# In each slot of TensorE's program, the summing products come ahead of the slot's other work

## The chip, the cores and the metric

One core of one Trainium2 chip runs the kernel. The metric is the device time of one execution in microseconds (us). All data are 32-bit floats.

## What is computed

A state-space mixer and a mixture of experts, each with a layer norm and a residual. The change touches the mixer alone. The reference of it, cut:

```python
proj = jnp.einsum('blh,he->bel', input_states, W_in)
hidden, gate = jnp.split(proj, 2, axis=1)
hidden = jax.nn.silu(conv(hidden) + conv_bias[None, :, None])      # 4 taps along l
dt, Bm, Cm = jnp.split(jnp.einsum('ble,ed->bld', hs_ble, W_x), [TR, TR + N], axis=-1)
dts = jax.nn.softplus(jnp.einsum('blr,re->ble', dt, W_dt) + b_dt)
dA = jnp.exp(dts[..., None] * A[None, None])
dBu = dts[..., None] * Bm[:, :, None, :] * hs_ble[..., None]
def step(state, inp):
    a, bu, c = inp
    state = a * state + bu
    y = jnp.einsum('ben,bn->be', state.astype(dtype), c)
    return (state, y)
y = (scan_out + hidden * D[None, :, None]) * jax.nn.silu(gate)
return jnp.einsum('bel,eh->blh', y, W_out)
```

There are 4096 tokens (4 sequences of 1024), 1024 channels, 16 states for each channel, and model width 512. `conv` stands for the depthwise convolution of the reference.

## The kernel before

**Tiling.** The tokens are cut into 8 chunks of 512, numbered 0 to 7 here; a chunk with an odd number is the second half of its sequence, and its scans start from kept states. The 1024 channels are 8 units of 128 partitions (`e`), and the 16 states are 8 groups of 2 (`g`). One unit and one group make a slot, so a chunk has 64 slots, s = 8e + g. While the slots of one chunk (`now`) run, the next chunk (`ready`) is normed, projected and convolved, and the chunk before (`done`) gets its output projection, its norms and its routing. Each engine has its own program, written out by hand slot after slot, and the engines meet through semaphores alone. `run_slots` rolls chunks 1 to 6 into a loop of two chunks a turn.

**One slot, engine by engine.** GpSimd (POOL) makes the input term (`input_term`, L497) in one of four buffers of `h_buf`; it first waits until TensorE has summed the group four slots back. ScalarE (ACT) makes the decays (`decay`, L698) in PSUM; VectorE (DVE) scans (L1066). The product with C is made by VectorE in the same slot (L1077), or, for the groups listed in `POOL_GROUPS`, by GpSimd two slots later (L507, after the input term of that slot). TensorE then adds the two states of the group into `y_p` with two identity matmuls (`sum_states`, L881). In a unit's first group, `sum_states` begins with `skip_term` (L874), which waits for VectorE's product of the unit before with its gate (`gate_y`, L1083); that one stands in VectorE's slot g = 1, behind the scans of that slot.

**Units' groups on GpSimd.** `POOL_GROUPS = [(0, 2, 4)] + [(0, 2, 4, 5)] * 5 + [(1, 4)] * 2`: a "POOL group" below is a slot with such a g.

**TensorE's other work in a slot** (`slot` of the tensor block, from L965 on), by tables of slot numbers at the head of the file:

- `project_dt` (L868) of the next unit at g = 2 and of the next chunk at s = 58; ScalarE's `softplus` waits for it three slots later.
- `ln1_transpose` (L808) at 4, 7, 7, 10.
- `project` (L821), two halves in the slots `PROJECT` = 12, 17, ..., 47 and the next one. It waits for VectorE's convolution (L1044, L1049) of the unit before it, which stands at the end of VectorE's slot of the same number. ScalarE's `last_tap` (L633) waits for it.
- `project_gate` (L834), two halves from `GATE` = 35, 38, 42, 45, 49, 52, 56, 59; ScalarE's `silu_gate` (L651) waits for it four slots later and must be done before the next one.
- `times_dt` (L845) at 52, 53, 56, and `times_bc` (L858) at 54 and 55. ScalarE copies their results (L663 at 59, L657 at 58) ahead of the decays that follow on its queue.
- `project_out` (L895) of `done`, three parts at g = 3, 4, 5 of units 0 to 3; VectorE's statistics (`finish_stats`, L1092) wait for the last part at s = 7, 15, 23, 31.
- `xf_transpose` (L908), `gate_logits` (L914), and at s = 47 `count_positions` (L927, L930), for which VectorE's routing (L1187) waits at s = 49. GpSimd's scatters (L533, two in each slot from 52 to 55, one in each of 56 to 63) wait for the routing's last step at VectorE's slot 50.

A 32-bit matmul of 512 columns appears in the trace as two records.

Of the kernel before, what the change touches and what calls it, by code (L numbers as in the profile page):

```python
# [138 lines left out]
def mixer(nc, keep_w, keep_slot, ident, minus_half, x, wpack, w_x, wgate, params, w_dt, w_out, gate_t, bias_bc,  # L139
          xe_d, x1_d, xft_d, bc_d):  # L140

    with ExitStack() as ctx:
# [140 lines left out]
        def wait_c_product(eng, ch, e, g):  # L283
            dve, pool = c_count(ch, e, g)
            if g in POOL_GROUPS[e]:
                eng.wait_ge(g_cp, pool)
            else:
                eng.wait_ge(v_cp, dve)
# [505 lines left out]
        def _(pe):  # L794
# [44 lines left out]
            def times_dt(ch, e):  # L839
                pe.wait_ge(a_hs, ch.unit(e + 1))  # L840
                if e == 0:

                    pe.wait_ge(s_wx, 16)
                    pe.wait_ge(v_conv, conv_all(ch, ET - 1))
                mm = nc.tensor.matmul(hid_p[:], wx_sb[:, e, 0:TR], hs_of(ch, e), start=(e == 0), stop=(e == ET - 1))  # L845
                if e == ET - 1:
                    mm.then_inc(t_dt, 1)
# [23 lines left out]
            def skip_term(ch, e):  # L871

                pe.wait_ge(v_y, ch.unit(e))
                nc.tensor.matmul(y_p[:], skip[:, e, :], hs_of(ch, e), start=True, stop=False)  # L874

            def sum_states(ch, e, g):
                if g == 0:
                    skip_term(ch, e)
                wait_c_product(pe, ch, e, g)
                for k in range(GN):  # L880
                    mm = nc.tensor.matmul(y_p[:], ident[:], h_buf[:, g % RING, k, :], start=False,  # L881
                                          stop=(g == NG - 1 and k == GN - 1))
                mm.then_inc(t_sum, 1)
# [65 lines left out]
            def slot(now, ready, done):  # L949
                if now is None and ready is not None:  # L950
                    for j in range(TT):
                        ln1_transpose(now, ready, j)
                    for e in range(ET):
                        for half in range(2):
                            project(ready, e, half)
                        for half in range(2):
                            project_gate(ready, e, half)
                    for e in range(ET):
                        times_dt(ready, e)
                    for e in range(ET):  # L960
                        times_bc(now, ready, e)
                    pe.wait_ge(s_wdt, 16)
                    project_dt(ready, 0, a_bc, 1)

                    pe.wait_ge(s_const, 48)  # L965
                    pe.wait_ge(g_setup, 11 + ET)
                    return
                if now is None:
                    for j in range(TT + 1):
                        if j < TT:  # L970
                            project_out(done, j, (0, ET))
                        if j > 0:
                            xf_transpose(now, done, j - 1)
                            gate_logits(done, j - 1)
                    count_positions(now, done)
                    return
                for s in range(SLOTS):
                    e, g = divmod(s, NG)
                    if e + 1 < ET and g == DT_OF_UNIT[0]:
                        dt_of_unit(now, ready, done, e)  # L980
                    if ready is not None:
                        for j in range(TT):
                            if s == LN1_TURN[j]:
                                ln1_transpose(now, ready, j)
                        for q in range(ET):
                            for half in range(2):
                                if s == PROJECT[q] + half:
                                    project(ready, q, half)
                                if s == GATE[q] + half:
                                    project_gate(ready, q, half)  # L990
                        for q in TIMES_DT.get(s, ()):
                            times_dt(ready, q)
                        for q in TIMES_BC.get(s, ()):
                            times_bc(now, ready, q)
                        if s == DT_OF_NEXT[0]:
                            project_dt(ready, 0, a_bc, ready.at(1, 1))
                    if done is not None:
                        if e < TT and g in OUT_PARTS:
                            project_out(done, e, OUT_PARTS[g])
                        if 1 <= e <= TT and g == 6:  # L1000
                            xf_transpose(now, done, e - 1)
                        if 2 <= e <= TT + 1 and g == 0:
                            gate_logits(done, e - 2)
                        if (e, g) == POSITIONS:
                            count_positions(now, done)
                    sum_states(now, e, g)

            run_slots(pe, slot)


# [716 lines left out]
```

## Time and profile before

| | |
|---|---|
| three runs | 3357.23, 3357.36, 3368.91 us; median 3357.36 |
| the profiled execution's own time | 3365.48 us |
| its span | 3363.8 us |
| share of the span busy | PE 83%, DVE 75%, POOL 65%, ACT 42%, PEld (weight loads) 38% |
| mixer, first to last slot | about 99 to 2557 us; the rest is loading ahead of it, its last norms, and the experts |
| first input term of chunks 3, 4, 5 | 1028.0, 1326.6, 1648.3 us |

The profiled execution lies 8.1 us above the median. A row of a timeline gives the start, the length, the engine, the line, the operation, what it writes and reads, how often it follows itself, and in brackets how long its engine had been idle and who ended that. A matmul's end is modelled: the next one starts before it.

### The profile page before, as it was taken

To read this page: it belongs to the slowest core of one execution; us is meant where nothing else is said; L and a number is where in the kernel's file an instruction comes from. 1 tells how busy PE (TensorE), PEld (TensorE's weight loads), DVE (VectorE), ACT (ScalarE), POOL (GpSimd) and SP (SyncE) were. 2 spreads that over 40 slices of the span, in tenths; PEclk is the share of its full clock that TensorE was granted. 3 is DMA by queue.
4 is the path that set the end of the run, shared out by engine and by line. 5 is a ranking of instruction groups with operands and counts; after the bars stand their busy time and mean duration, and the time that the engine had idled before them with its cause. 6 is when DMAs were issued, how large, how long until landed. Compare 5 with 4: busy or idle time off the path is not lost. (4 is left out here: it accounts for less than half of the span.)

```text
span 3363.8 us, 29230 instructions
## 1 busy us (share of the span) xinstructions
PE 2788.3 (83%) x6880; PEld 1277.9 (38%) x6880; DVE 2520.1 (75%) x3006; ACT 1419.3 (42%) x2181; POOL 2178.2 (65%) x1359
## 2 busy tenths in 40 slices
PE   8577889788787988887888888788756599899998
PEld 3123344333333433333333333333323466444443
DVE  2599899889988988999899789989895222244445
ACT  3355656455544655554556455554422122100000
POOL 0587789688668968976898698679964200233433
PEclk9789999889888989988999899998878799999999
DMA  3412401131022114010311121121001488622221
GB/s 110 163 69 72 176 23 46 49 137 41 29 74 89 42 33 142 23 37 27 128 35 38 46 98 38 32 91 43 25 4 38 158 273 270 240 85 72 74 64 55
DMA packets 117444, 276.57 MB, mean 82 GB/s; under 512 B 22080, under 2 KB 22336, under 8 KB 112800
## 3 DMA queue, kind: packets, MB, share of 16 engines
q1 hardware_dynamic: 83872, 218.45, 19.4%
q0 software_dynamic: 25088, 39.59, 3.4%
q10 hardware_dynamic: 8320, 16.78, 1.3%
q8 instruction: 50, 0.82, 0.1%
q14 instruction: 114, 0.93, 0.1%
HBM read 226.28 MB, written 92.80 MB: 95 GB/s over the span
## 5 line engine op out<-in xcount | busy, mean ns | idle before, releaser
L497 POOL TENSOR_TENSOR h_buf<-dtu,b_bc 128x1024 f32<-128x1024 f32 x512 | 1207.1, 2365 | 239.8 <-PE y_p L881 226.1
L881 PE MATMUL y_p<-h_buf,ident 128*128 128x512 f32 x2048 | 1069.2, 656 | 233.3 <-POOL h_buf L507 205.3
L698 ACT ACTIVATE a_p<-dts,par 128x512 f32<-128x512 f32 x1024 | 669.6, 682 | 791.3 <-DVE h_buf L1077 541.0
L881 PEld LDWEIGHTS y_p<-h_buf,ident 128*128 128x128 f32 x2048 | 410.8, 208 | 813.5 <-issue 457.1
L507 POOL TENSOR_TENSOR h_buf<-h_buf,c_bc 128x1024 f32<-128x1024 f32 x216 | 512.6, 2373 | 91.4 <-ACT state L680 49.0
L1066 DVE TENSOR_TENSOR_SCAN a_p<-a_p,state,h_buf 128x512 f32<-128x512 f32 x296 | 363.8, 1274 | 42.4 <-POOL h_buf L497 34.6
L821 PE MATMUL hid_p<-xnt,wp 128*128 128x512 f32 x512 | 276.4, 670 | 116.6 <-DVE hs L1049 96.3
L1066 DVE TENSOR_TENSOR_SCAN a_p<-a_p,h_buf 128x512 f32<-128x512 f32 x296 | 345.8, 1213 | 34.2 <-POOL h_buf L497 28.2
L1077 DVE TENSOR_TENSOR h_buf<-a_p,c_bc 128x1024 f32<-128x1024 f32 x296 | 360.5, 1218 | 4.2
L1066 DVE TENSOR_TENSOR_SCAN h_buf<-a_p,state,h_buf 128x512 f32<-128x512 f32 x216 | 264.1, 1267 | 39.5 <-POOL h_buf L497 29.3
L1066 DVE TENSOR_TENSOR_SCAN h_buf<-a_p,h_buf 128x512 f32<-128x512 f32 x216 | 251.0, 1207 | 33.4 <-POOL h_buf L497 26.9
L834 PE MATMUL out_p<-xnt,wg 128*128 128x512 f32 x512 | 253.6, 622 | 23.9 <-ACT gy L651 23.9
L1583 PE MATMUL bank_p<-xfc,sup 128*128 128x512 f32 x512 | 226.0, 596 | 11.3 <-DMA xfc<-xft_scratch 11.3
L1595 PE MATMUL bank_p<-sdown,hsh 128*128 128x512 f32 x512 | 224.3, 592 | 0.0
L821 PEld LDWEIGHTS hid_p<-xnt,wp 128*128 128x128 f32 x512 | 105.0, 213 | 271.6 <-issue 152.3
L895 PE MATMUL out_p<-wout_sb,gy 128*128 128x512 f32 x448 | 207.6, 596 | 0.0
L1616 ACT ACTIVATE relu_s<-bank_p 128x512 f32<-128x512 f32 x64 | 38.3, 598 | 386.8 <-PE bank_p L1583 386.8
L487 POOL TENSOR_TENSOR dtu<-dts,hs 128x512 f32<-128x512 f32 x64 | 81.7, 1276 | 155.8 <-DVE dts L1056 155.8
L1044 DVE SCALAR_TENSOR_TENSOR hs<-hid_p,par,hs 128x511 f32<-128x511 f32 (+2 forms) x192 | 142.7, 743 | 50.2 <-ACT tail L639 45.7
L533 POOL DMA_INDIRECT xe_scratch<-xf,slot_now x128 | 128.5, 1004 | 77.9 <-issue 56.4
L1550 POOL DMA_INDIRECT rows<-ye_scratch,slots x128 | 133.1, 1040 | 70.4 <-issue 39.0
L1364 POOL DMA_DIRECT2D ye_scratch<-yo x32 | 23.0, 719 | 239.3 <-DVE yo L1449 224.3
(152 smaller groups left out, 3196.2 us busy)
## 6 DMA issues: line engine op xcount, KB each, us to landing
b_bc<-bc_scratch SPq DMA_DIRECT2D x64, 512.0 KB, 7.8
c_bc<-bc_scratch SPq DMA_DIRECT2D x64, 512.0 KB, 7.9
we<-in_wexp SPq DMA_DIRECT2D x32, 1024.0 KB, 7.0
wp<-in_wpack SPq DMA_DIRECT2D x66, 256.0 KB, 2.7
wg<-in_wgate SPq DMA_DIRECT2D x64, 256.0 KB, 2.7
xe_scratch<-xf ACTq DMA_DIRECT2D x8, 2048.0 KB, 7.6
xe<-xe_scratch SPq DMA_DIRECT2D x32, 512.0 KB, 3.8
ye_scratch<-yo POOLq DMA_DIRECT2D x32, 512.0 KB, 7.3
```

Source lines behind the costliest of these rows:

```text
L497: nc.gpsimd.tensor_tensor(h_buf[:, g % RING], dtu[:, e % 2, :].unsqueeze(1).to_broadcast((P, GN, CH)), b_bc[:, g * GN:(g + 1) * GN, :], AL ...
L507: nc.gpsimd.tensor_tensor(h_buf[:, g % RING], h_buf[:, g % RING], c_bc[:, g * GN:(g + 1) * GN, :], ALU.mult).then_inc(g_cp, 1)
L698: nc.scalar.activation(bank_of(g, k), dts[:, e % 2, :], ACT.Exp, scale=a_neg[:, e, n:n + 1]).then_inc(a_exp, 1)
L821: mm = nc.tensor.matmul(hid_p[:], wp[:, e % 2, k * P:(k + 1) * P], xnt[:, k, :], start=(k == 0), stop=(k == KH - 1))
L834: mm = nc.tensor.matmul(out_p[:], wg[:, e % 2, k * P:(k + 1) * P], xnt[:, k, :], start=(k == 0), stop=(k == KH - 1))
L881: mm = nc.tensor.matmul(y_p[:], ident[:], h_buf[:, g % RING, k, :], start=False, stop=(g == NG - 1 and k == GN - 1))
L895: mm = nc.tensor.matmul(out_bank(ch, j), gy[:, ch.half, k, j * P:(j + 1) * P], wout_sb[:, k, :], start=(k == 0), stop=(k == ET - 1))
L1044: V.scalar_tensor_tensor(into[:, s:], hid_p[:, 0:CH - s], tap, into[:, s:], op0=ALU.mult, op1=ALU.add).then_inc(v_conv, 1)
L1066: V.tensor_tensor_scan(h if g in POOL_GROUPS[e] else bank_of(g, k), bank_of(g, k), h, state[:, e, n:n + 1] if ch.half else 0.0, ALU.mult, ...
L1077: V.tensor_tensor(h_buf[:, g % RING], a_p[:, (g % BANKS) * GN:(g % BANKS + 1) * GN, :], c_bc[:, g * GN:(g + 1) * GN, :], ALU.mult).then_in ...
L1583: mm = nc.tensor.matmul(up_p[m % 4][:].rearrange("p (i t) -> p i t", i=TT), sup[:, k, m * P:(m + 1) * P], xfc[:, ch.half, :, k * P:(k + 1) ...
L1595: mm = nc.tensor.matmul(down_p[j][:], hsh[:, ch.half, m, j * P:(j + 1) * P], sdown[:, m, :], start=(m == 0), stop=(m == KHS - 1))
```

## The change

`sum_states` of a slot, with its `skip_term`, moves from the end of TensorE's slot to its beginning. Nothing else moves; the instructions of the other engines and queues are the same, in the same order.

```diff
@@ -976,6 +976,7 @@
                     return
                 for s in range(SLOTS):
                     e, g = divmod(s, NG)
+                    sum_states(now, e, g)
                     if e + 1 < ET and g == DT_OF_UNIT[0]:
                         dt_of_unit(now, ready, done, e)
                     if ready is not None:
@@ -1003,7 +1004,6 @@
                             gate_logits(done, e - 2)
                         if (e, g) == POSITIONS:
                             count_positions(now, done)
-                    sum_states(now, e, g)
 
             run_slots(pe, slot)
```

TensorE's program at slots 46 to 48 of an odd chunk, before. (`REGISTER_ALU` at L286 or L288 works out the count that the sum behind it waits for, and marks where a sum begins; `out_p<-xnt,wg` is the gate projection, `hid_p<-xnt,wp` the projection.)

```order
L834 MATMUL out_p<-xnt,wg 128x512 x2
L288 REGISTER_ALU
L881 MATMUL y_p<-h_buf,ident 128x512 x2
L818 REGISTER_ALU
L819 REGISTER_ALU
L821 MATMUL hid_p<-xnt,wp 128x512 x2
L920 ISA
...
L930 MATMUL misc_p<-chosen,ones 128x32 x4
L288 REGISTER_ALU
L881 MATMUL y_p<-h_buf,ident 128x512 x2
L821 MATMUL hid_p<-xnt,wp 128x512 x2
L874 MATMUL y_p<-hs,skip 128x512
```

The same place now:

```order
L834 MATMUL out_p<-xnt,wg 128x512 x2
L288 REGISTER_ALU
L881 MATMUL y_p<-h_buf,ident 128x512 x2
L818 REGISTER_ALU
L819 REGISTER_ALU
L821 MATMUL hid_p<-xnt,wp 128x512 x2
L920 ISA
...
L930 MATMUL misc_p<-chosen,ones 128x32 x4
L874 MATMUL y_p<-hs,skip 128x512
L288 REGISTER_ALU
L881 MATMUL y_p<-h_buf,ident 128x512 x2
L821 MATMUL hid_p<-xnt,wp 128x512 x2
```

The rows look alike because the pattern repeats, but the sum ahead of the first projection half was that of slot 46 and is now that of slot 47. Behind the counting stood the sum of slot 47; now the skip term and the sum of slot 48 stand there, and the second projection half comes after them.

TensorE's program at slots 55 to 57, before (`hid_p<-hs,wx_sb` is the product with dt's weights, `misc_p<-hs,wx_sb` that with B's and C's):

```order
L858 MATMUL misc_p<-hs,wx_sb 32x512
L288 REGISTER_ALU
L881 MATMUL y_p<-h_buf,ident 128x512 x2
L834 MATMUL out_p<-xnt,wg 128x512 x2
L845 MATMUL hid_p<-hs,wx_sb 128x512 x3
L874 MATMUL y_p<-hs,skip 128x512
L288 REGISTER_ALU
L881 MATMUL y_p<-h_buf,ident 128x512 x2
```

And now:

```order
L858 MATMUL misc_p<-hs,wx_sb 32x512
L874 MATMUL y_p<-hs,skip 128x512
L288 REGISTER_ALU
L881 MATMUL y_p<-h_buf,ident 128x512 x2
L834 MATMUL out_p<-xnt,wg 128x512 x2
L845 MATMUL hid_p<-hs,wx_sb 128x512 x3
```

The sum of slot 55 has gone ahead of slot 55's products, and the skip term and the sum of slot 56 ahead of the gate projection and the three products of slot 56.

## Rows read from the trace of the kernel before

**Rows 1.** Windows: stretch, us, busy of PE PEld DVE ACT POOL, PEclk, DMA, GB/s

```profile
99.00:2557.00 2458.00, 1974.14 (x4512) 850.12 (x4512) 2194.39 (x2475) 1288.63 (x1953) 1948.79 (x1044) 0.90 0.18 63
...
1277.70:1281.10 3.40, 3.15 (x4) 1.51 (x5) 3.37 (x4) 3.35 (x5) 3.23 (x3) 0.50 0.00 0
```

**Rows 2.** Waits of DVE, 100 to 2700 us: total us, times, longest

```profile
DVE a_p L1066 <- POOL h_buf L497: 62.9, 54, 4.4
...
DVE gy L1083 <- PE y_p L881: 50.9, 20, 5.2
```

**Rows 3.** Waits of PE in the same stretch

```profile
PE y_p L881 <- POOL h_buf L507: 205.3, 99, 15.9
...
PE hid_p L821 <- DVE hs L1049: 96.3, 26, 7.6
```

**Rows 4.** Timeline of PE, chunk 3, slot 47

```profile
1244.91 3.78 PE L821 MATMUL hid_p<-xnt,wp 128*128 128x512 f32 x4 [5.54 <-DVE hs L1044]
...
1254.32 3.37 PE L881 MATMUL y_p<-h_buf,ident 128*128 128x512 f32 x4
```

**Rows 5.** Timeline of DVE, slot 49 of chunk 3, then of chunk 4

```profile
1251.15 2.45 DVE L1066 TENSOR_TENSOR_SCAN h_buf<-a_p,state,h_buf 128x512 f32<-128x512 f32 x2
1257.82 0.69 DVE L1083 TENSOR_TENSOR gy<-y_p,gy 128x512 f32<-128x512 f32 x1 [4.21 <-PE y_p L881]
...
1574.09 0.69 DVE L1083 TENSOR_TENSOR gy<-y_p,gy 128x512 f32<-128x512 f32 x1 [1.64 <-PE y_p L881]
```

**Rows 6.** Timeline of POOL and DVE, chunk 4, slots 36 and 37

```profile
1485.93 2.36 POOL L497 TENSOR_TENSOR h_buf<-dtu,b_bc 128x1024 f32<-128x1024 f32 x1 [7.59 <-PE y_p L881]
...
1493.05 2.34 DVE L1066 TENSOR_TENSOR_SCAN h_buf<-a_p,h_buf 128x512 f32<-128x512 f32 x2 [0.62 <-POOL h_buf L497]
```

**Rows 7.** Timeline of PE, chunk 3, slots 10 to 13

```profile
1075.60 0.60 PE L808 MATMUL hid_p<-ident,x_in 128*128 128x128 f32 x4
1077.98 1.98 PE L881 MATMUL y_p<-h_buf,ident 128*128 128x512 f32 x4 [1.79 <-POOL h_buf L507]
...
1091.82 1.88 PE L895 MATMUL out_p<-wout_sb,gy 128*128 128x512 f32 x4
1093.54 1.88 PE L881 MATMUL y_p<-h_buf,ident 128*128 128x512 f32 x4
```

**Rows 8.** Timeline of DVE, chunk 3, slots 15 and 17

```profile
1093.74 0.70 DVE L1092 BATCH_NORM_STATS2 st<-out_p 128x6 f32<-128x512 f32 x1 [1.68 <-PE out_p L895]
...
1098.06 1.29 DVE L1066 TENSOR_TENSOR_SCAN a_p<-a_p,state,h_buf 128x512 f32<-128x512 f32 x1 [0.58 <-POOL h_buf L497]
```

**Rows 9.** PE and DVE, chunk 3: output projection and its statistics, slots 5 to 7

```profile
1057.18 1.88 PE L895 MATMUL out_p<-wout_sb,gy 128*128 128x512 f32 x4
...
1061.38 0.69 DVE L1092 BATCH_NORM_STATS2 st<-out_p 128x6 f32<-128x512 f32 x1
```

**Rows 10.** The same pair, slots 29 to 31

```profile
1159.40 1.88 PE L895 MATMUL out_p<-wout_sb,gy 128*128 128x512 f32 x4
...
1161.90 0.69 DVE L1092 BATCH_NORM_STATS2 st<-out_p 128x6 f32<-128x512 f32 x1
```

**Rows 11.** Timeline of DVE, chunk 7, slot 16

```profile
2335.60 2.46 DVE L1066 TENSOR_TENSOR_SCAN h_buf<-a_p,state,h_buf 128x512 f32<-128x512 f32 x2 [1.43 <-POOL h_buf L497]
```

**Rows 12.** Timeline of PE, chunk 3, slots 52 to 56

```profile
1277.94 3.50 PE L834 MATMUL out_p<-xnt,wg 128*128 128x512 f32 x4 [3.86 <-ACT gy L651]
...
1296.29 3.62 PE L858 MATMUL misc_p<-hs,wx_sb 128*32 128x512 f32 x8
...
1303.37 2.74 PE L845 MATMUL hid_p<-hs,wx_sb 128*128 128x512 f32 x6
```

**Rows 13.** POOL, ACT and DVE, chunk 3: GpSimd's product of slot 52, copy, scan

```profile
1278.44 2.37 POOL L507 TENSOR_TENSOR h_buf<-h_buf,c_bc 128x1024 f32<-128x1024 f32 x1
...
1306.15 0.59 ACT L663 COPY dt_t<-hid_p 128x512 f32<-128x512 f32 x1 [4.36 <-PE hid_p L845]
...
1311.34 2.46 DVE L1066 TENSOR_TENSOR_SCAN h_buf<-a_p,state,h_buf 128x512 f32<-128x512 f32 x2 [1.44 <-POOL h_buf L497]
```

## The prediction

> **What bounds the kernel now.** I read the busy time by engine first. In the mixer VectorE is busy 2194 of 2458 us, 89%, ahead of TensorE's 1974 and GpSimd's 1949 [rows 1]. So a gain has to come out of VectorE's idle time, some 260 us at most, and a loss has to reach VectorE. Of the waits that VectorE has, the ones that TensorE's order can touch are those for an input term of GpSimd (62.9 us in one of the two groups) and those of the gate product for a finished unit, 50.9 us in 20 places [rows 2]. TensorE waits far more: 205.3 us for GpSimd's products with C, and 96.3 us in its projections for the convolution [rows 3]. The reader is to see that these are idle times of an engine that does not set the pace.
>
> The order of TensorE is a chain of sums with something between each two. The change puts the same piece of work one sum later: what stood ahead of sum s now stands behind it. Every sum comes earlier or at the same time; all other work comes later, by its own sum, and by what it used to do while TensorE waited for that sum's operand. No instruction is added or removed, and the queues of SP, GpSimd, ScalarE and VectorE keep their order. I call VectorE's stretch to its slot n "slot n".
>
> **What gets earlier.** Slot 47 is the clearest place. There the projection of unit 7 waits 5.54 us for the convolution, then comes the counting of positions, and the sum of slot 47 starts only at 1254.32 [rows 4], though VectorE makes its operand ahead of that convolution. VectorE has finished its scans of slot 49 at 1251.15 + 2.45 = 1253.6 and waits until 1257.82 for that sum [rows 5]. Now the sum goes ahead of the projection and is done while that one still waits. The next thing on VectorE is a routing step that needs the counting, which ends at about 1254.3 as before, or a little later. So of 4.21 us I take 3.9. In an even chunk the wait is 1.64, and all of it goes, 1.6. Each stands in three chunks (1, 3, 5 and 2, 4, 6; chunk 0 has no routing and chunk 7 no projection): 3 x 3.9 + 3 x 1.6 = **-16.5 us**. In even chunks the projection of unit 4 stalls the sum of slot 32 in the same way, and GpSimd's input term of slot 36 waits 7.59 us for it; but VectorE loses only 0.62 there, being far behind GpSimd [rows 6]: 3 x 0.6 = **-1.8 us**. The same is true of GpSimd's waits for the sums of slots 42 and 47: they go, and turn into GpSimd's waits for VectorE's scans or for the routed slots.
>
> **What gets later.** The output projection of `done` has its last part in slots 5, 13, 21 and 29, and VectorE takes its statistics two slots on. Take slot 13 of chunk 3. Four records of 512 columns occupy TensorE for 1093.54 - 1091.82 = 1.72 us, two for 0.86 [rows 7]. At slot 10 TensorE waits 1.79 us for GpSimd's product, and did dt's projection (0.86) and a transpose (at most 0.6, I take 0.5) just before that. These now come behind the wait. The sum of slot 13 also goes ahead of the last part, 1.72. Nothing after slot 10 had a wait that could swallow it. The last part ends 0.86 + 0.5 + 1.72 = 3.1 us later. VectorE already waited 1.68 us for it [rows 8], so all 3.1 are felt. At slot 17 VectorE had waited 0.58 for GpSimd [rows 8], which gives that much back: 2.5. The delay at slot 7 (the projection's last part stands at 1057.18, 1.72 long, the statistics at 1061.38 [rows 9], which 0.86 + 1.72 later is 1061.5, a stall of 0.1 us and of what the new wait for slot 4's product adds, up to 1.8) is not added: slot 15's wait, anchored on GpSimd, takes it in. At slot 31 the last part started at 1159.40 and ended at 1161.12; with 0.86 + 1.72 it ends at 1163.7, where the statistics began at 1161.90 without a wait [rows 10]: 1.8. Small waits for GpSimd behind it give back some 0.3. At slot 23 the second convolution makes VectorE late enough. That is 4.0 a chunk, six chunks: **+24 us**. In chunk 7 each of slots 15, 23, 31 would stall about 2 us (GpSimd's product, sum 1.72, last part 1.72, against input term, scans and product of VectorE), but VectorE waits 1.43 for GpSimd in the slot behind [rows 11]; three times 0.6, and little at slot 7: **+2 us**.
>
> **The end of a chunk.** From slot 50 on GpSimd is full of scatters and VectorE waits for its input terms. TensorE used the time ahead of slot 52's sum for a gate projection, for which it waited 3.86 us [rows 12]. Now that work stands behind a sum whose operand is ready at 1278.44 + 2.37 = 1280.8 [rows 13]. From there it has, to the last product of dt: five sums and three gate halves at 1.72, eight dt products at 0.86, two sets of B and C products at 3.6, a skip term at 0.86, together 13.8 + 6.9 + 7.2 + 0.9 = 28.8, so 1309.6, and 1.7 more if the first 3.4 us run at half clock, as the stretch from 1277.7 did after an idle time of the same sort [rows 1]. Before, the last product ended about 1306.1, where ScalarE's copy began after a wait of 4.36 [rows 13]. ScalarE's decays of slot 60 stand behind that copy: 1311.3 + 0.6 + 0.7 = 1312.6 against VectorE's scan at 1311.34, +1.3, or -0.4 at full clock. Against that, the sum of slot 55 comes about 2 us earlier, but VectorE, freed there, meets GpSimd's full queue. In even chunks everything had been slower and it comes out near -0.3. Sum: 3 x 1.3 - 3 x 0.3 = **+3 us**.
>
> **The skill's view.** Rows 1 to 3 show a VectorE at 89% and waits of TensorE that do not reach it. The Trainium skill, page "Perfetto Trace Analysis", section "Optimization Strategies", sets as the goal a matmul engine that is used as much as possible and idles for no other engine. By that goal alone a reader would count the 96.3 us of rows 3 as gained and forecast 3261. By the trace only what reaches VectorE counts, the 18 us above.
>
> **The sum.** -16.5 - 1.8 + 24 + 2 + 3 = +11 us, 0.3%. Against the profiled execution's own 3365.5 this gives 3376; against the median, 8.1 us lower, **3368 us**. A measurement can tell 0.5%, 17 us, from no change.
>
> **Rivals.**
>
> 1. *Slower, the half clock.* TensorE now waits idle where it used to do dt's projection, and the records behind an idle time can run at half clock. What decides is whether the stretch behind the waits at slots 2, 10, 26 and 52 falls to 1.2 GHz. Each such fall costs 3.4 us at half speed, 1.7; three of the four sit ahead of an output projection that VectorE waits for. Price: 1.7 x 3 x 7 = 36 us on top, 3404. For it: such drops are in the trace already. Against it: TensorE's idle time in all does not grow. Chance 0.2, and 0.15 that the stalls at slots 7, 15 and 31 are all felt in full, one after the other, which with 1.5 us more a chunk also passes 3374.
> 2. *Faster, the end of the chunk opens.* If the sums of slots 55 and 56, some 2 to 4 us earlier, are what GpSimd's terms of slots 59 and 60 and the gate product of slot 57 hang on, and ScalarE's copies keep up, 4 us a chunk come free for seven chunks: 11 - 3 - 28 = -20, 3337. For it: 50.9 us of VectorE's waits are for that product. Against it: rows 12 and 13, the copies. Chance 0.11.
> 3. *Nothing is felt.* The output projection's delay is swallowed by GpSimd's slack ahead of VectorE, and slot 49's gain too: 3357. Chance 0.12; it lies within my 0.5%.
> 4. *TensorE sets the pace after all*: the chain of sums ends the slots, and the 96.3 us that projections held it up [rows 3] come off, 3261. With VectorE at 89% it would need every one of these waits to be on the path. Chance 0.02. This is what the goal of the Trainium skill's page "Perfetto Trace Analysis" leads to.
>
> My forecast has 0.4. So within 0.5% lie 0.4 + 0.12 = 0.52, faster 0.11 + 0.02 = 0.13, slower 0.2 + 0.15 = 0.35. The low end, 3338, is rival 2; the high end, 3398, takes most of rival 1.
>
> **What would show it.** In the changed profile, VectorE's wait for `y_p` at slot 49 is gone or under 0.4 us. Its waits for `out_p` (L1092) rise from 1.7 us in slot 15 to 4 to 5, and new ones of 1 to 2 us stand at slots 7 and 31. TensorE's wait in L821 for the convolution stays, but no sum stands behind it. ScalarE's wait ahead of L663 grows. GpSimd's waits for `y_p` shrink by half or more. I am wrong if the waits for `out_p` stay as they are, or if VectorE's waits for input terms in slots 56 to 63 shrink by more than 3 us a chunk.

## The result, and the profile after

Four runs of the changed kernel took 3401.72 to 3417.45 us, median 3411.16, beside 3358.99 for four of the kernel before: a ratio of 1.0147 with a 95% interval of 1.0114 to 1.018. **It is 1.5% slower**, 52 us by the medians; 3368 had been forecast, with 3398 as the high end. In a second comparison the same pair gave 1.0119 (1.0102 to 1.0136), 41 us: the changed kernel's median was 3409.77 there, and that of the kernel before 3369.18. One of the ten executions of kernel 3 below took 4409.28 us at a mean granted clock of 0.614, and its ratio leaves it out.

The profiled execution took 3407.19 us, with a span of 3405.6: 41.8 more than before. The mean granted clock over the span is 0.915 (before 0.916).

Windows of the changed kernel (us, busy of PE, PEld, DVE, ACT, POOL, PEclk, DMA, GB/s): the mixer, and the start of slot 52's sum in chunk 3:

```profile
99.00:2600.00 2501.00, 1967.17 (x4515) 844.92 (x4516) 2173.35 (x2475) 1281.31 (x1952) 1945.68 (x1043) 0.90 0.18 62
1302.40:1305.97 3.57, 3.57 (x4) 1.51 (x5) 3.54 (x4) 3.53 (x5) 3.15 (x3) 0.50 0.12 42
```

The engines did the same work in a mixer that is some 42 us longer, at the same mean clock of 0.90 as in [rows 1]. VectorE's busy time even fell by 21 us (the last section says why), so its idle time grew by 64. Its waits, 100 to 2700 us (total us, times, longest), the counterpart of [rows 2]:

```profile
DVE st L1092 <- PE out_p L895: 55.0, 19, 5.4
DVE a_p L1066 <- ACT a_p L698: 50.1, 39, 3.3
DVE h_buf L1066 <- ACT a_p L698: 42.9, 16, 5.6
DVE a_p L1066 <- POOL h_buf L497: 41.4, 25, 4.8
...
DVE gy L1083 <- PE y_p L881: 27.8, 13, 4.7
DVE h_buf L1066 <- POOL h_buf L497: 24.6, 25, 3.9
```

The gate product's waits fell from 50.9 to 27.8 us and those for input terms from 62.9 to 41.4 in the first group. In their place stand two kinds that were small before: VectorE waits 55.0 us for the output projection (10.5 before), and 93 us for ScalarE's decays (6.9 before). Not all of the 93 is new time. 14.9 of it stands at slot 0 of the chunks, where the waits for GpSimd fell from 18.5 to 5.5; 31.4 stands in slots 1 to 51 and 46.6 from slot 52 on. TensorE's waits, the counterpart of [rows 3]:

```profile
PE y_p L881 <- POOL h_buf L507: 323.7, 113, 17.4
PE y_p L874 <- DVE gy L1083: 184.6, 49, 9.8
...
PE hid_p L821 <- DVE hs L1049: 12.7, 4, 3.5
```

Its wait for the convolution has gone from 96.3 to 12.7, just as the new order intends, and it came back as waits of the sums: 205.3 has become 323.7, and the skip terms' waits of 108.6 are 184.6. Over the two windows TensorE's idle time grew from 484 to 534 us. TensorE now stands at the head of a slot with work behind it that could run.

**Where in the mixer.** For each chunk I took the time from VectorE's first scan of slot 2 to that of slot 52, and on to slot 62:

| chunk | 0 | 1 | 2 | 3 | 4 | 5 | 6 | 7 | sum of the changes |
|---|---|---|---|---|---|---|---|---|---|
| slots 2 to 52, before | 220.3 | 234.7 | 253.0 | 233.0 | 250.7 | 234.4 | 249.7 | 222.8 | |
| after | 222.6 | 235.3 | 253.6 | 237.3 | 253.4 | 235.1 | 261.4 | 222.3 | +22.4 |
| slots 52 to 62, before | 45.2 | 46.6 | 52.2 | 46.6 | 49.1 | 47.9 | 49.2 | 43.8 | |
| after | 53.9 | 50.5 | 52.5 | 50.2 | 50.3 | 49.3 | 50.9 | 43.7 | +20.7 |

Half of the loss lies between slots 52 and 62, where +3 had been forecast, and 8.7 us of it in chunk 0, for which nothing had been. Chunk 6's +11.7 is of this execution: in a second profile of the same kernel chunks 2, 4 and 6 lost 7.3, 10.8 and 4.7 between slots 2 and 52, and the sums over the chunks were +25.0 and +20.8.

**Slot 49**, the gain. VectorE in chunk 3, slots 47 to 49 (the counterpart of [rows 5]):

```profile
1268.96 2.88 DVE L1176 TENSOR_TENSOR x_in<-x_in,score 128x512 f32<-128x512 f32 x1
...
1277.54 2.45 DVE L1066 TENSOR_TENSOR_SCAN h_buf<-a_p,state,h_buf 128x512 f32<-128x512 f32 x2
1279.90 0.67 DVE L1083 TENSOR_TENSOR gy<-y_p,gy 128x512 f32<-128x512 f32 x1
```

The wait of 4.21 us is gone; the gate product begins as soon as the scans are done. L1176, 0.68 us long before, takes 2.88 (more on that in the last section).

**Slot 15**, a loss that was forecast. TensorE, then VectorE, in chunk 3 (the counterparts of [rows 7] and [rows 8]):

```profile
1096.95 1.98 PE L881 MATMUL y_p<-h_buf,ident 128*128 128x512 f32 x4 [3.08 <-POOL h_buf L507]
1098.78 1.02 PE L868 MATMUL misc_p<-dt_t,wdt_sb 128*128 128x512 f32 x2
...
1110.93 1.45 PE L881 MATMUL y_p<-h_buf,ident 128*128 128x512 f32 x3
...
1116.28 0.70 DVE L1092 BATCH_NORM_STATS2 st<-out_p 128x6 f32<-128x512 f32 x1 [4.80 <-PE out_p L895]
```

The wait of 1.68 us is one of 4.80, +3.1 as worked out; in even chunks 1.8 became 5.4. New ones stand at slot 7 of even chunks (2.4 to 2.5 us) and at slot 31 of chunks 1 to 6 (1.2 to 3.7 us). At slot 35 of these chunks VectorE then waits 0.6 to 2.3 us for ScalarE's next step of the same norm (L703), which was not forecast.

**Slot 14**, a loss that was not. The dt projection (L868) in the rows above ends a wait of ScalarE's, whose decays VectorE needs:

```profile
1099.84 0.69 ACT L670 ACTIVATE dts<-misc_p,par 128x512 f32<-128x512 f32 x1 [3.82 <-PE misc_p L868]
...
1102.80 2.52 ACT L698 ACTIVATE a_p<-dts,par 128x512 f32<-128x512 f32 x4
...
1103.53 2.47 DVE L1066 TENSOR_TENSOR_SCAN a_p<-a_p,state,h_buf 128x512 f32<-128x512 f32 x2 [1.06 <-ACT a_p L698]
```

TensorE does 0.86 us of work only after it has waited 3.08 us for GpSimd's product and summed it. Before, that work stood ahead of the wait. ScalarE's softplus waits for it, its four activations run, and the decays stand behind them.

**Slot 41**, another loss that was not. VectorE's gate product there waits for slot 39's sum. Before, then after, in chunk 3 (the TensorE rows are the sums of slots 37 and 39 in the changed kernel):

```profile
1202.33 0.69 DVE L1083 TENSOR_TENSOR gy<-y_p,gy 128x512 f32<-128x512 f32 x1 [0.35 <-PE y_p L881]
...
1215.59 1.98 PE L881 MATMUL y_p<-h_buf,ident 128*128 128x512 f32 x4 [0.93 <-POOL h_buf L507]
...
1224.71 1.88 PE L881 MATMUL y_p<-h_buf,ident 128*128 128x512 f32 x4
...
1226.72 0.69 DVE L1083 TENSOR_TENSOR gy<-y_p,gy 128x512 f32<-128x512 f32 x1 [2.42 <-PE y_p L881]
```

The sum of slot 37 waits for GpSimd with a projection half behind it that used to stand ahead of it. That half now comes between this sum and the next ones, and slot 39's sum starts 13.86 us after slot 38's first scan instead of 11.54. So a sum can come later, too: the one behind a sum that waits. It costs 2.1 us in each of chunks 1, 3 and 5; in chunks 2 and 4 the same wait fell from 1.5 to 0.5.

**The end of a chunk.** TensorE in chunk 3, slots 52 to 56 (the counterpart of [rows 12]), then ScalarE and VectorE (of [rows 13]); the first scan of slot 52 is the first row:

```profile
1293.50 1.27 DVE L1066 TENSOR_TENSOR_SCAN h_buf<-a_p,state,h_buf 128x512 f32<-128x512 f32 x1
...
1302.40 3.78 PE L881 MATMUL y_p<-h_buf,ident 128*128 128x512 f32 x4 [4.84 <-POOL h_buf L507]
1305.97 2.42 PE L834 MATMUL out_p<-xnt,wg 128*128 128x512 f32 x4
...
1331.17 2.74 PE L845 MATMUL hid_p<-hs,wx_sb 128*128 128x512 f32 x6
...
1333.95 0.59 ACT L663 COPY dt_t<-hid_p 128x512 f32<-128x512 f32 x1 [5.21 <-PE hid_p L845]
1334.43 1.31 ACT L698 ACTIVATE a_p<-dts,par 128x512 f32<-128x512 f32 x2
1335.76 1.28 ACT L651 ACT_TABLE_LOAD   x1
1337.38 0.60 ACT L651 ACTIVATE gy<-out_p 128x512 f32<-128x512 f32 x1 [0.34 <-PE out_p L834]
1338.00 1.28 ACT L782 ACT_TABLE_LOAD   x1
...
1335.16 2.46 DVE L1066 TENSOR_TENSOR_SCAN h_buf<-a_p,state,h_buf 128x512 f32<-128x512 f32 x2 [3.28 <-ACT a_p L698]
1340.02 2.47 DVE L1066 TENSOR_TENSOR_SCAN a_p<-a_p,state,h_buf 128x512 f32<-128x512 f32 x2 [2.40 <-ACT a_p L698]
```

TensorE idles 4.84 us ahead of slot 52's sum, with a gate half and products of dt behind it. From there on it is busy without a gap until dt's last product ends at 1333.75, 40.3 us after slot 52's first scan (before: 34). VectorE then waits twice: at slot 60 for the decays behind the copy, and at slot 61 for those behind a table load, a gate's SiLU and another table load. Its wait for `y_p` at slot 57 is still 3.88 us.

### The profile page after: what moved, and what is told of

The parts are those of the page before. It is cut to its first block and busy times, and to the rows that moved or that the text cites. A ratio compares the mean times of both kernels' runs of the same rounds, so it can differ in the third digit from the quotient of the medians.

```text
span 3405.6 us, 29230 instructions
## 1 busy us (share of the span) xinstructions
PE 2780.1 (82%) x6880; PEld 1271.7 (37%) x6880; DVE 2498.6 (73%) x3006; ACT 1412.6 (41%) x2181; POOL 2175.2 (64%) x1359
## 5 line engine op out<-in xcount | busy, mean ns | idle before, releaser
L881 PE MATMUL y_p<-h_buf,ident 128*128 128x512 f32 x2048 | 1090.6, 664 | 339.0 <-POOL h_buf L507 323.7
L497 POOL TENSOR_TENSOR h_buf<-dtu,b_bc 128x1024 f32<-128x1024 f32 x512 | 1206.6, 2364 | 184.7 <-PE y_p L881 169.5
L1066 DVE TENSOR_TENSOR_SCAN a_p<-a_p,state,h_buf 128x512 f32<-128x512 f32 x296 | 363.7, 1274 | 46.0 <-POOL h_buf L497 21.3
L1066 DVE TENSOR_TENSOR_SCAN a_p<-a_p,h_buf 128x512 f32<-128x512 f32 x296 | 345.9, 1214 | 53.1 <-ACT a_p L698 29.8
L1077 DVE TENSOR_TENSOR h_buf<-a_p,c_bc 128x1024 f32<-128x1024 f32 x296 | 360.7, 1219 | 4.2
L1066 DVE TENSOR_TENSOR_SCAN h_buf<-a_p,state,h_buf 128x512 f32<-128x512 f32 x216 | 263.9, 1268 | 38.4 <-ACT a_p L698 21.8
L1066 DVE TENSOR_TENSOR_SCAN h_buf<-a_p,h_buf 128x512 f32<-128x512 f32 x216 | 250.8, 1207 | 44.3 <-ACT a_p L698 21.1
L821 PE MATMUL hid_p<-xnt,wp 128*128 128x512 f32 x512 | 250.2, 615 | 14.2 <-DVE hs L1049 12.7
L874 PE MATMUL y_p<-hs,skip 128*128 128x512 f32 x128 | 99.7, 871 | 184.6 <-DVE gy L1083 184.6
L1044 DVE SCALAR_TENSOR_TENSOR hs<-hid_p,par,hs 128x511 f32<-128x511 f32 (+2 forms) x192 | 142.8, 744 | 50.2 <-ACT tail L639 45.1
```

Source lines behind the costliest of these rows:

```text
L497: nc.gpsimd.tensor_tensor(h_buf[:, g % RING], dtu[:, e % 2, :].unsqueeze(1).to_broadcast((P, GN, CH)), b_bc[:, g * GN:(g + 1) * GN, :], AL ...
L821: mm = nc.tensor.matmul(hid_p[:], wp[:, e % 2, k * P:(k + 1) * P], xnt[:, k, :], start=(k == 0), stop=(k == KH - 1))
L1044: V.scalar_tensor_tensor(into[:, s:], hid_p[:, 0:CH - s], tap, into[:, s:], op0=ALU.mult, op1=ALU.add).then_inc(v_conv, 1)
L1066: V.tensor_tensor_scan(h if g in POOL_GROUPS[e] else bank_of(g, k), bank_of(g, k), h, state[:, e, n:n + 1] if ch.half else 0.0, ALU.mult, ...
L1077: V.tensor_tensor(h_buf[:, g % RING], a_p[:, (g % BANKS) * GN:(g % BANKS + 1) * GN, :], c_bc[:, g * GN:(g + 1) * GN, :], ALU.mult).then_in ...
```

## The experiments

Each kernel was run beside the kernel before on its own chip (3366 to 3370 us, median), so the ratios compare. "The changed kernel" is 1.0119 and 1.0147 in that measure. In kernels 3 to 9 and in 11 and 13, the lines behind the edit have numbers 4 higher than in the changed kernel, so that L1070 is L1066.

| kernel | median us | ratio (95%) |
|---|---|---|
| the changed kernel again | 3409.77 | 1.0119 (1.0102 to 1.0136) |
| 1, output projection ahead | 3397.19 | 1.0085 (1.0068 to 1.0102) |
| 2, dt's projection ahead | 3397.42 | 1.0091 (1.0068 to 1.0114) |
| 3, slots 52 to 63 old | 3372.53 | 1.0009 (0.9999 to 1.0019) |
| 4, slot 56 old | 3411.46 | 1.0115 (1.0098 to 1.0133) |
| 5, slot 52 old | 3377.38 | 1.0036 (1.0018 to 1.0054) |
| 6, before, tail first | 3382.28 | 1.0041 (1.0027 to 1.0055) |
| 7, before, slot 47 first | 3355.98 | 0.9964 (0.9952 to 0.9977) |
| 8, before, `PROJECT` first | 3381.16 | 1.0040 (1.0029 to 1.0052) |
| 9, before, 47 and 55 first | 3355.90 | 0.9963 (0.9949 to 0.9977) |
| 10, as 9, gate half behind | 3360.09 | 0.9974 (0.9964 to 0.9984) |
| 11, changed, three places old | 3340.54 | 0.9910 (0.9890 to 0.9931) |
| 12, as 11, 55 first | 3336.99 | 0.9912 (0.9891 to 0.9932) |
| 13, as 11, slot 52 alone old | 3343.53 | 0.9931 (0.9912 to 0.9951) |

**The changed kernel again.** No edit.

> The changed kernel itself once more, as the bar for the other kernels of this group on the same chip. Theory A (the loss is a sum of stalls of VectorE that the change makes) and theory B (a single slow program layout or chip) part here: A expects 1.4 to 1.6% over the kernel before, as first measured; B allows under 1%.

1.0119 lies between the two: under A's 1.4 to 1.6%, and over B's 1%. On another chip the loss is smaller and still there, so it belongs to the program and not to one chip. It is the bar for the kernels below.

### Undoing one part of the change

**1. The output projection ahead of the sum.**

```diff
+                    if done is not None and e < TT and g in OUT_PARTS:
+                        project_out(done, e, OUT_PARTS[g])
                     sum_states(now, e, g)
...
-                        if e < TT and g in OUT_PARTS:
-                            project_out(done, e, OUT_PARTS[g])
```

> The changed kernel (3411 us), but the output projection stays ahead of the slot's sum; all else stays behind it. Theory A, late work: VectorE's waits for out_p in L1092 (2.4 at slot 7 of even chunks, about 5 at slot 15, 1.9 to 3.7 at slot 31) fall back to some 1.7 at slot 15 alone; that is 5 us in odd and 9.5 us in even chunks, less 1 to 2 us that small waits for GpSimd give back, so about 35 us: 3376 us. Theory B, half clock: TensorE's records run at 1.2 GHz for longer behind the new idle times, which the place of the output projection changes little: at most 10 us gained, over 3400 us.

3397.19, 13 us under the repeated changed kernel (11 by the ratios), and 21 above what theory A asked for; the gain is slightly more than B allowed. VectorE's waits for `out_p` have fallen from 55.0 to 4.7 us, and those for decays, 93 us in the changed kernel, have grown to 101:

```profile
DVE a_p L1066 <- ACT a_p L698: 64.0, 51, 3.3
...
DVE h_buf L1066 <- ACT a_p L698: 36.7, 12, 5.6
```

So a stall was real, and it was not the main one.

**2. dt's projection ahead of the sum** (slots with g = 2).

```diff
-                    sum_states(now, e, g)
                     if e + 1 < ET and g == DT_OF_UNIT[0]:
                         dt_of_unit(now, ready, done, e)
+                    sum_states(now, e, g)
```

> The changed kernel, with the unit's dt projection alone ahead of the sum again (slots g = 2). Theory A: ScalarE's softplus of units 2, 3 and 4 is no longer late, VectorE's waits for decays at slots 14, 22 and 30 (1.1 to 3.3 us in some chunks) go, and the output projection, behind it, comes 0.86 us earlier: 1 to 3 us a chunk, 8 to 20 us under the changed kernel. Theory B (these waits are taken from waits that stand behind them anyway): under 5 us gained.

12 us under the changed kernel (9 by the ratios), within what theory A asked. The two groups of waits for decays fall from 50.1 and 42.9 to 33.7 and 32.5 us, and the one at slot 14 of chunk 3 is gone.

**3. The old order from slot 52 on.**

```diff
+                    sum_first = s < 52
+                    if sum_first:
+                        sum_states(now, e, g)
...
-                    sum_states(now, e, g)
+                    if not sum_first:
+                        sum_states(now, e, g)
```

> The changed kernel with the old order in slots 52 to 63 of every chunk. Theory A: VectorE's waits for ScalarE's decays at slots 60 and 61 (3.2 and 2.5 us, at 1.5 and 1.1 before) go back, 3 us in each of seven chunks, and chunk 0 loses its 3.9 us ahead of slot 57; the wait for y_p at slot 57 of even chunks comes back, 2.1 in three: 21 + 4 - 6 = 19 us gained, 3392 us. Theory B: under 5 us, 3406 to 3411 us. If only the end of the chunk mattered it would be 3359 us.

3372.53: more than theory A expected to be won, by a good deal, and far from B. This is the largest part of the loss, 37 us by the medians. (Its profiled execution took 3384.21, while the other eight that the ratio uses took 3370.01 to 3375.11, so the trace shows less of it than the median does.) Slots 52 to 62 take 372.9 us over the chunks here. That is 28.4 less than in the changed kernel, and also 7.7 less than in the kernel before, though their order is the old one (kernel 11 has 373.4). Windows of these slots in chunk 3, before and in kernel 3:

```profile
1271.96:1318.56 46.60, 42.60 (x94) 16.89 (x95) 36.09 (x34) 31.35 (x42) 41.15 (x26) 0.96 0.39 135
1285.65:1330.68 45.03, 42.60 (x99) 16.84 (x98) 36.08 (x33) 31.35 (x42) 41.09 (x26) 1.00 0.43 147
```

The half-clock stretch of [rows 1] is not there, and the gate half at slot 52 waits 2.43 us instead of 3.86. So the new order ahead of slot 52 makes the old end of the chunk faster than it was.

**4 and 5. One slot in the old order**: `sum_first = s != 56`, and `sum_first = s != 52`, in the same edit.

> The changed kernel, but in slot 56 alone the three products of dt and the gate half go ahead of the skip term and the sum again. Theory A (at the end of a chunk the loss is ScalarE's copy of dt, L663, and the decays behind it, which wait for the last product of L845): the last product comes 0.86 + 1.72 = 2.6 us earlier, ScalarE's wait ahead of the decays of slots 60 and 61 shrinks from 3.3 and 2.5 us to under 1.5 each, and seven chunks give 2.5 to 3 us each: 18 to 21 us under the changed kernel. Theory C (the loss there comes from GpSimd's scatters and input terms, which are late for the shift of slots 52 to 55): under 5 us gained. Against it stands slot 57, where the sum of slot 56 isn't waited for by VectorE, so nothing is lost there.

Nothing gained, and both theories missed why. The copy of dt does come earlier, and the waits for decays shrink from 3.28 and 2.40 to 0.4 and 1.11. But now GpSimd's input term of slot 60 waits for slot 56's sum, and VectorE for that term. GpSimd, VectorE, chunk 3:

```profile
1334.75 2.34 POOL L497 TENSOR_TENSOR h_buf<-dtu,b_bc 128x1024 f32<-128x1024 f32 x1 [4.78 <-PE y_p L881]
...
1337.30 2.46 DVE L1070 TENSOR_TENSOR_SCAN h_buf<-a_p,state,h_buf 128x512 f32<-128x512 f32 x2 [4.68 <-POOL h_buf L497]
```

TensorE itself is late at slot 56, and the order within the slot only chooses who feels it. What made it late was then open; kernel 5 asks that.

> The changed kernel with slot 52 alone in the old order (gate half and products of dt ahead of its sum). In the changed kernel TensorE waits 4.84 us idle in chunk 3 for the operand of slot 52's sum, and everything of slots 52 to 56 stands behind it. Theory H (the loss at the end of a chunk is this idle time, which a gate half and two products of dt used to fill): the last product of dt ends some 3 to 4 us earlier against slot 52's scans, VectorE's waits for decays at slots 60 and 61 fall under 1 us, the stretch from slot 52 to 62 goes from 50.2 to 47 us or less in chunk 3 and from 53.9 to 48 or less in chunk 0, and the whole gains 15 to 25 us on the changed kernel. Theory I (the sum of slot 56 and the copy of dt compete for TensorE whatever its place, as with slot 56 alone in the old order, which gained nothing): under 6 us gained.

3377.38, ratio 1.0036 against 1.0119 and 1.0147: 28 us by the ratios' smaller distance. Theory I falls. H has the place right, and the gain is above its 15 to 25. TensorE in chunk 3, slots 52 on, and VectorE at slots 52, 60, 61 and 62:

```profile
1289.33 1.96 PE L834 MATMUL out_p<-xnt,wg 128*128 128x512 f32 x4 [1.86 <-ACT gy L651]
1291.12 1.88 PE L845 MATMUL hid_p<-hs,wx_sb 128*128 128x512 f32 x4
1292.84 3.60 PE L881 MATMUL y_p<-h_buf,ident 128*128 128x512 f32 x8
...
1283.36 2.45 DVE L1070 TENSOR_TENSOR_SCAN h_buf<-a_p,state,h_buf 128x512 f32<-128x512 f32 x2
...
1319.91 2.46 DVE L1070 TENSOR_TENSOR_SCAN h_buf<-a_p,state,h_buf 128x512 f32<-128x512 f32 x2 [2.08 <-ACT a_p L698]
1324.63 2.47 DVE L1070 TENSOR_TENSOR_SCAN a_p<-a_p,state,h_buf 128x512 f32<-128x512 f32 x2 [2.26 <-ACT a_p L698]
1328.33 2.47 DVE L1070 TENSOR_TENSOR_SCAN a_p<-a_p,state,h_buf 128x512 f32<-128x512 f32 x2
```

The gate half and the dt products now fill the time until GpSimd's product ends, at 1292.21, and the sums follow at 1292.84 without a wait. TensorE waits 1.86 us (for ScalarE, ahead of the gate half) instead of 4.84, and its next four records take 1.79 us, at a granted clock of 1.00, where the first four behind the 4.84 took 3.57 at 0.50. The idle time and the half clock go together here, and no kernel parts them. From slot 52's first scan to slot 62's it is 1328.33 - 1283.36 = 45.0 us, against 50.2 in the changed kernel and 46.6 before; in chunk 0, 47.9 against 53.9. One detail of H missed: the waits for decays at slots 60 and 61 stay, 2.1 and 2.3 us, since VectorE no longer waits 3.9 us for `y_p` at slot 57 and reaches them sooner.

### One part of the change alone, on the kernel before

The edit is that of kernel 3, with another condition.

**6. `sum_first = s >= 52`.**

> The kernel before, with the sum first in slots 52 to 63 alone. Theory A (the stalls add up, the end of a chunk costs by itself what it costs in the changed kernel, 3.1 us a chunk in the traces, less 1 to 2 us that the earlier sum of slot 55 gives at slot 57): 8 to 22 us slower than before. Theory D (the end costs only together with the delays ahead of it, since the difference between the changed kernel and the one with the old end was 46 us of medians but 23 us of profiled executions): under 5 us slower. Theory E (the end costs 46 us by itself): over 35 us slower.

+13 us, theory A. In its trace slots 52 to 62 are 17.6 us longer over the chunks, and 6.8 of it stand in chunk 0. Taking the tail back from the changed kernel gave 37 by medians and 28.4 in the traces of slots 52 to 62. 7.7 of the 10.8 between the traces is what kernel 3 showed: with the new order ahead of it, the old tail is faster than that of the kernel before. Where the rest of the 24 between 37 and 13 lies, these runs don't show.

**7. `sum_first = s == 47`.**

> The kernel before (3359 us), the sum first in slot 47 alone. Theory A: VectorE's wait for y_p at slot 49 goes, 4.2 in odd and 1.6 in even chunks. What GpSimd, now earlier, takes back on VectorE in slot 47 (L1176, 2.9 against 0.7 us) costs some 2 us a chunk: 3 x 2.2 + 3 x 0 = 7 to 17 us gained, 3342 to 3352 us. Rival: the end of the chunk hangs on other waits and gives nothing on, 3359 us.

-12 us, in the range. In chunk 3 slot 49 is 3.4 us shorter and slot 47 1.4 longer.

**8. `sum_first = s in PROJECT`.**

> The kernel before, the sum first in the eight slots of the projections' first halves (12, 17, ..., 47). Theory A: as the kernel with slot 47 alone, and a further 0.6 us in even chunks at slots 36 and 37, less what the output projection of slot 12 costs at slot 15 (it ends one sum later at most, 1.7 us in six chunks, 10 us): 3345 to 3360 us. Rival: the sums freed at slots 22, 32, 37, 42 let GpSimd run ahead and VectorE gains at all of them: under 3335 us.

+13 us where a gain had been expected: a clear miss. Slot 49's gain is there (-3.4 us in chunk 3), but VectorE's waits for `out_p` rise from 10.5 to 25.8 us, and at slot 41 of odd chunks one of 3.8 us for `y_p` stands, larger than the 2.4 of the changed kernel. Which of the eight slots cost what was not tried apart.

**9 and 10. `sum_first = s in (47, 55)`**, and then in slot 56 the gate half behind the sum as well:

```diff
-                                if s == GATE[q] + half:
+                                if s == GATE[q] + half and s != 56:
...
                     if not sum_first:
                         sum_states(now, e, g)
+                    if s == 56 and ready is not None:
+                        project_gate(ready, GATE.index(56), 0)
```

> The kernel before, with the sum first in slots 47 and 55 alone. Slot 47 alone gave 12 us. In slot 55 the sum goes ahead of a 3.5 us set of B and C products; the products of dt in slot 56 keep their place, since the same work lies ahead of them. VectorE waits 3.9 us (odd chunks) and 2.7 us (even) at slot 57 for that sum. Theory A (what is taken from VectorE's wait for y_p is kept where no copy of ScalarE is made later): 2 to 3.5 us a chunk for seven chunks on top of the 12, 3356 - 14 to 24 = 3332 to 3342 on the scale of a before of 3368. Rival, as the prediction had it (VectorE, freed at slot 57, meets GpSimd's full queue): within 5 us of the kernel with slot 47 alone, 3351 to 3361.

No gain over slot 47 alone; the prediction's rival is right. In chunk 3 slot 57 is 3.5 us shorter and slot 59 3.3 longer. GpSimd, then VectorE:

```profile
1297.28 2.34 POOL L497 TENSOR_TENSOR h_buf<-dtu,b_bc 128x1024 f32<-128x1024 f32 x1 [2.92 <-PE y_p L881]
...
1299.83 2.46 DVE L1070 TENSOR_TENSOR_SCAN h_buf<-a_p,state,h_buf 128x512 f32<-128x512 f32 x2 [4.68 <-POOL h_buf L497]
```

> The kernel with the sum first in slots 47 and 55, and in slot 56 the gate half (L834) moved behind the sum. In the run before, 3.5 us came free at slot 57 and 3.3 went lost at slot 60, where GpSimd's input term waited 2.9 us for the sum of slot 56, which stands behind a gate half, three products of dt and a skip term. Theory F (TensorE's work between the sums of slots 55 and 56 is what that term waits for): the sum comes 1.7 us earlier, and 1.5 us a chunk come free in seven chunks: 8 to 12 us under the kernel with 47 and 55. Theory G (GpSimd is full of scatters there whatever TensorE does): within 4 us of it.

Theory F falls. GpSimd's wait for the sum fell from 2.92 to 1.22 us, but slot 57's sum came later instead, and its input term waits 1.64 at slot 61. 3360.09 us is 4 above kernel 9.

### The three places together

**11. dt's projection and the output projection ahead of the sum, and the old order from slot 52 on**: the edits of kernels 1, 2 and 3 together.

> The changed kernel, with dt's projection of the unit and the output projection ahead of the sum again, and the old order from slot 52 on. What is left of the change is that projections, transposes, gate halves and the counting stand behind their slot's sum. Theory A (the loss is three stalls: output projection, end of chunk, ScalarE's decays of slots 14, 22 and 30 that wait for dt's projection): with the three gone, the gains of slot 49 stay, and it comes at 3345 to 3360 on the scale of a before of 3368. Theory B (the moved projections themselves cost something, since the kernel with the projecting slots alone lost 13 us): 3375 or more.

3340.54 us, 0.9910: 0.9% faster than the kernel before, under what theory A had asked for; theory B falls. The single steps took 13, 12 and 37 us from the changed kernel's 3410; together they took 69. Kernel 3 differs from kernel 11 by the first two alone and lies 32 us above it, so these two are worth more together than the 25 they gave one by one. What is left of the change gains 29 us on the kernel before (3369.86). VectorE's waits:

```profile
DVE h_buf L1070 <- POOL h_buf L497: 66.4, 50, 8.7
DVE a_p L1070 <- POOL h_buf L497: 52.4, 45, 2.8
DVE gy L1087 <- PE y_p L881: 28.3, 11, 4.9
DVE a_p L1070 <- ACT a_p L698: 21.0, 24, 3.3
...
DVE st L1096 <- PE out_p L895: 9.3, 9, 2.6
```

The 22.6 us that the gate product no longer waits are kept here, and the waits for `out_p` are back at 9.3.

**12 and 13.** Kernel 11 with `s < 52 or s == 55` and the gate half of kernel 10; kernel 11 with `s != 52`.

> The kernel with the three old places, plus the sum first in slot 55 and the gate half of slot 56 behind its sum. If theories A and F hold and add up, it is the fastest of all, 3335 to 3350 on the scale of a before of 3368. If theory B holds, it lies with the kernel with the three old places, and the kernel with slots 47 and 55 and the gate half behind is faster.

> As the kernel with the three old places, but of slots 52 to 63 only slot 52 keeps the old order. Theory H: no stall for dt's copy, and VectorE's wait for y_p at slot 57 (2.4 us in odd chunks) goes too: at or up to 10 us under the kernel with the three old places, 3330 to 3341 on the scale of a before of 3369. Theory I: the waits at slots 60 and 61 are there again, 12 us or more above it, 3353 or more.

3336.99 and 3343.53, ratios 0.9912 and 0.9931: neither can be told from kernel 11 (0.9910). Kernel 12 lies in its range, though theory F, which the range leaned on, had fallen. Kernel 13 is about 3346 on the scale of a before of 3369, some 5 above H's range and 7 below I's: in chunk 3 the wait at slot 57 is gone, as H said, but VectorE waits 2.1 and 2.3 us for decays at slots 60 and 61, which H excluded.

## Why the prediction was wrong

**The forecast was +11 us, the result +52 (+41 in the second comparison).** By its own steps:

- *Slot 49, -16.5.* Right in kind, smaller in size. The wait is gone; alone it was worth 12 us (kernel 7), as slot 47 gives 1.4 us back.
- *Slots 15, 31 and 7, +24.* The mechanism is right. That slot 15's +3.1 came out to the tenth is partly luck: counted from slot 10's first scan, VectorE's statistics start 3.7 us later in chunk 3 (27.91 for 24.25), and 0.5 of that had already gone into the wait for decays at slot 14 and does not show as a wait for `out_p`. Slot 31 came out at +1.2 to +3.7 for 1.8, and slot 7 of even chunks, taken as swallowed by slot 15, at +2.4. The waits for `out_p` grew by 44.5 us in all. Removing them alone gave 13 us (kernel 1). The waits for decays grew in their place, and with dt's projection ahead as well the two gave 32 (kernel 11 against 3).
- *dt's projection: the step that was missing.* I counted its 0.86 us as something ahead of the output projection and never asked who waits for its own result. ScalarE's softplus does, and the decays stand behind that on its queue. Measured: 12 us alone.
- *"Every sum comes earlier or at the same time."* This premise is wrong. Where a sum waits for its operand, the work that used to fill that wait now stands ahead of the next sum. Slot 41 of odd chunks shows it, +2.1 us in each of three chunks that the sum of terms did not have.
- *Slots 36 and 37, -1.8, and chunk 7, +2.* Neither came. VectorE's wait at slot 37 is 0.70 and 0.69 us in chunks 2 and 4 (0.67 and 0.62 before), and chunk 7 is 0.5 us shorter between slots 2 and 52.
- *The end of a chunk, +3.* **The step that failed most.** The term measured 21 in the trace and 13 to 37 in the runs. The chain on TensorE was counted nearly right: worked out, dt's last product came 39 us after slot 52's first scan, half clock included, and it was 40.3. What I left out is what hangs on it. Only slot 60 was priced, and slot 61 stands behind two table loads and a SiLU; chunk 0 was not looked at, where the SiLU of slot 56 is late as well and VectorE waits 3.85 us at slot 57; and even chunks were given a gain (-0.3) where they lost 0.3 to 1.7.
- *Rival 1, half clock.* Its price of 36 us on top did not come. The mean granted clock is 0.915 for 0.916, and the mixer's 0.90 both times. Slot 52's sum does run its first 3.57 us at 0.50 (1.2 GHz) after 4.84 us of idle TensorE, but such a stretch was there before, on the gate half [rows 1, 12]. What was said against it, that TensorE's idle time does not grow, is wrong: it grew by 50 us.
- *Rival 2, the end opens.* It fell: the waits for `y_p` at slot 57 went in even chunks, and the copies did not keep up. *Rival 4, TensorE sets the pace.* It fell: the 96.3 us that the projections waited fell to 12.7 and the kernel got slower. The goal of the Trainium skill's page "Perfetto Trace Analysis", section "Optimization Strategies", is a matmul engine that is used as much as possible. Read from these 96.3 us alone, it gave 3261; in this trace TensorE's idle time moved to its sums, 118 us more there, and its use fell from 83% to 82% of the span.
- *What I said would show it.* The wait at slot 49 is gone, that at slot 15 rose to 4.8 to 5.4, and ScalarE's ahead of L663 grew from 4.36 to 5.21 in chunk 3. The new ones at slot 31 reach 3.7 for 1 to 2, and at slot 7 only even chunks have one. GpSimd's waits for `y_p` fell from 226.1 to 169.5 us, a quarter and not half. "TensorE's wait in L821 stays, but no sum stands behind it" is wrong: by the time it gets there, the convolution is done.

The chain on TensorE was worked out, and the waits of the others not followed to their end: that is the fault in one sentence. What stays open is a part of why the tail weighs 37 us when it is taken from the whole change and 13 when it is added to the kernel before: the traces of slots 52 to 62 account for 10.8 of these 24.

## What to carry to other kernels

Work ahead of a step that waits is a filler for that wait: before moving it behind, look at how long the step waits, and put behind it only what nobody needs soon. Here putting the sum first paid where its operand was ready and the other work was not (slot 47), and cost where the operand was late (dt's projection at g = 2, slot 52). The work that is put behind such a sum also delays the sum after it (slot 39). And of each step made late, follow its own reader through that engine's whole queue: the decays behind a softplus, a copy or a table load were the larger part of this loss, though no decay had been moved.

## What the runs showed of the hardware

VectorE's elementwise operations whose inputs all lie in SBUF lasted, in nearly all cases, until GpSimd's running tensor operation ended. Before the change, VectorE at slot 49 of chunk 3 and GpSimd beside it:

```profile
1261.44 1.49 DVE L1191 SCALAR_TENSOR_TENSOR slot_f<-idx_f,pos 128x16 f32<-128x16 f32 x1
...
1260.09 2.81 POOL L507 TENSOR_TENSOR h_buf<-h_buf,c_bc 128x1024 f32<-128x1024 f32 x1
```

L1191 handles 16 elements a partition and ends at 1262.93, GpSimd's product at 1262.90; in the changed kernel, with GpSimd idle beside it, it takes 0.18 us. L1176 is the opposite case, free before (0.68 us) and held after (2.88), half a microsecond past the end of the input term that began at 1268.93 and took 2.36. It can also fall on the other engine: in chunks 1 and 5 the input term began 0.02 us ahead of L1176 as well, and there L1176 took its 0.68 and the input term 2.92 and 2.91. In the trace of the changed kernel this holds for 32 of 32 cases of the one-element L1028 (0.15 us alone) and 60 of 60 of L1049 (0.22 alone, 1.3 to 1.7 on average with GpSimd busy), where the GpSimd operation had over 0.3 us to go. It holds for none of 97 of L1044, 192 of L1077 or 49 of L1083, each with one input in PSUM, and for none of 21 of L1105, a statistic with a single input. The tensor-scalar L1179 and L1194, which have one tensor input, were held up in 6 of 6, so the number of inputs alone is not the rule. So a gain that moves routing work under GpSimd's terms gives part of itself back, as slot 47 does here. The change as a whole works the other way: by the end of the mixer VectorE spent 13 us less in L1049, 8 in L1191, 7 in L1028 and 6 in L1133, all of this kind, which outweighs the lines that grew and leaves its busy time 21 us lower. This was read from the traces, and no kernel was built to test it alone.
